# Splitting fp32 TensorE products of 128 outputs into two column tiles of 64 outputs

### What is the reference?

```python
# layer 1 conditioning: a GRU over 128 steps, state (8, 128)
z = jax.nn.sigmoid(xzt + h @ U_z + vz)
r = jax.nn.sigmoid(xrt + h @ U_r + vr)
hh = jnp.tanh(xht + r * h @ U + vh)
h_new = (1.0 - z) * h + z * hh
...
# layers 1 and 2, mixture of 8 experts (128 -> 512 -> 128), all experts for all tokens
h = jax.nn.gelu(jnp.einsum('bsd,edf->bsef', x, W1) + b1, approximate=False)
all_out = jnp.einsum('bsef,efd->bsed', h, W2) + b2
...
# layer 3 conditioning: a plain recurrence over 128 steps, state (8, 128)
next_h = jnp.tanh(xw_t + prev_h @ Wh)
...
# layer 3, mixture of 12: first products, gelu, second products
```

### What was edited?

Each recurrent product (GRU gates, GRU candidate, plain recurrence) and each second product of layers 1 and 2 becomes two products: outputs 0 to 63 with weight columns 0 to 63, and outputs 64 to 127 with weight columns 64 to 127. Both stream the same moving operand and write the same columns of the same PSUM bank on different partitions. Signals stay on the last product. The projections, all of layer 0's expert products and all of layer 3's expert products stay whole.

```diff
+TILE_M = 64
...
+            def thin(bank, cols, w, rhs):
+
+                for col in range(0, P, TILE_M):
+                    last = mm(bank[at(col, TILE_M), cols], w[:, at(col, TILE_M)], rhs, False, False, True)
+                return last
+
...
                 for g in (1, 0):
-                    mm((ZR, HH)[g][:, at(step % CT * B, B)], gru_u[:, g, :], h, False, False, True).then_inc(gru_zr, 1)
+                    thin((ZR, HH)[g], at(step % CT * B, B), gru_u[:, g, :], h).then_inc(gru_zr, 1)
...
-                mm(HH[:, at(N + step % CT * B, B)], gru_u[:, 2, :], rh[:, :], False, False, True).then_inc(gru_hh, 1)
+                thin(HH, at(N + step % CT * B, B), gru_u[:, 2, :], rh[:, :]).then_inc(gru_hh, 1)
...
-                mm(ZR[:, at(step % CT * B, B)], rnn_w[:, 1, :], h3[:, at(step * B, B)], False, False, True).then_inc(rnn_pre, 1)
+                thin(ZR, at(step % CT * B, B), rnn_w[:, 1, :], h3[:, at(step * B, B)]).then_inc(rnn_pre, 1)
...
-                    last = mm(Y[j % 2][:, cols], w[:, q, :], gated[:, n % 4, at(h * N, N)], q == 0, q == Q - 1)
+                    for col in range(0, P, TILE_M):
+                        last = mm(Y[j % 2][at(col, TILE_M), cols], w[:, q, at(col, TILE_M)], gated[:, n % 4, at(h * N, N)],
+                                  q == 0, q == Q - 1)
```

### What did one profiled run look like?

How to read it: one execution, slowest core, us unless ns; L and a number is a source line. 1 busy time by engine, 2 the same in 40 slices (tenths; PEclk the granted TensorE clock), 3 DMA queues, 4 the chain that set the end, 5 groups by cost and what they waited for, 6 DMA issues and landing times.

```text
span 597.6 us, 11463 instructions
## 1 busy us (share of the span) xinstructions
PE 586.4 (98%) x4002; PEld 540.9 (91%) x4002; DVE 336.0 (56%) x1070; ACT 287.3 (48%) x955; POOL 137.6 (23%) x468
## 2 busy tenths in 40 slices
PE   8989999999999999999999999999999999999997
PEld 8779888899999999999999999989999899898996
DVE  3784645764554354454644555379795763775414
ACT  2466655655655455555555566666733323312210
POOL 3236233212222222222222220000211321312410
PEclk9999999999999999999999999999999999999999
DMA  9999900002001111001020021380503002002000
GB/s 251 310 318 130 79 5 1 2 2 72 1 1 32 43 36 38 1 5 68 5 69 2 0 73 69 75 141 2 177 1 107 6 6 108 4 6 106 10 0 10
DMA packets 55315, 35.45 MB, mean 59 GB/s; under 512 B 29993, under 2 KB 48985, under 8 KB 54745
## 3 DMA queue, kind: packets, MB, share of 16 engines
q1 hardware_dynamic: 52848, 33.93, 24.1%
q10 hardware_dynamic: 2408, 0.78, 0.7%
HBM read 34.06 MB, written 0.64 MB: 58 GB/s over the span
## 4 chain that ended last, share of the span: by engine, by line
PE 88%; DVE 7%; issue 2%; ACT 2%; POOL 1%; DVEq 0%; POOLq 0%
PE Y L1597 36%; PE U L1597 33%; PE ZR L1597 8%; PE HH L1597 8%; PE M L1597 3%; DVE acc_a L976 2%; DVE cmp_a L968 0%; ACT L816 0%; PE M L1613 0%; DVE rh L976 0%; DVE h L1077 0%; ACT cand_keep L781 0%; DVE acc_b L976 0%; DVE l_x_lo L968 0%; DVE h_gru L1060 0%
## 5 line engine op out<-in xcount | busy, mean ns | idle before, releaser
L803 ACT ACTIVATE gated<-U,b1T 128x256 f32<-128x256 f32 x256 | 106.7, 472 | 0.0
L1597 PE MATMUL U<-l_x_hi,l_up_hi 128*128 128x256 f32 x256 | 83.4, 326 | 0.0
L1060 DVE TENSOR_TENSOR_SCAN h_gru<-blend,cand_keep 128x16 f32<-128x16 f32 x128 | 25.2, 197 | 96.4 <-ACT cand_keep L781 83.5
L685 POOL TENSOR_SCALAR blend<-zr_s 128x8 f32<-128x8 f32 x128 | 26.5, 207 | 216.7 <-ACT zr_s L777 216.7
L785 ACT ACTIVATE h<-ZR,rnn_b 128x8 f32<-128x8 f32 x128 | 34.3, 268 | 78.5 <-PE ZR L1597 76.9
L1597 PE MATMUL U<-l_x_lo,l_up_hi 128*128 128x256 f32 x256 | 72.0, 281 | 0.0
L1597 PE MATMUL U<-l_x_hi,l_up_lo 128*128 128x256 f32 x256 | 71.6, 280 | 0.0
L1597 PE MATMUL Y<-gated,l_dn 128*128 128x256 f32 x256 | 69.6, 396 | 0.0
L781 ACT ACTIVATE cand_keep<-HH 128x8 f32<-128x8 f32 x128 | 22.9, 179 | 91.9 <-PE HH L1597 91.7
L1597 PE MATMUL U<-scaled_hi,l_up_hi 128*128 128x256 f32 x192 | 57.5, 299 | 0.0
L1597 PE MATMUL U<-scaled_lo,l_up_hi 128*128 128x256 f32 x192 | 54.2, 282 | 0.0
(11 more groups left out here) (280 smaller groups left out, 1363.0 us busy)
## 6 DMA issues: line engine op xcount, KB each, us to landing
l_bc<-dw SPq DMA_DIRECT2D x4, 1536.0 KB, 6.3
stage<-L_ffn_W_dram SPq DMA_DIRECT2D x4, 768.0 KB, 15.4
w_raw<-L_ffn_W_dram SPq DMA_DIRECT2D x12, 256.0 KB, 5.5
l_bc<-dmix SPq DMA_DIRECT2D x9, 256.0 KB, 3.8
l_bc<-dmix SPq DMA_DIRECT2D x3, 768.0 KB, 5.2
l_up_raw<-L_ffn_W_dram SPq DMA_DIRECT2D x1, 2048.0 KB, 11.7
l_up_raw<-L_ffn_w_dram SPq DMA_DIRECT2D x1, 2048.0 KB, 13.4
l_weighted<-dmix SPq DMA_DIRECT2D x3, 512.0 KB, 4.7
```

Of the source, the lines that this page charges most:

```text
L685: nc.gpsimd.tensor_scalar(z_part, zr_s[:, 0, :], 0.5, 0.5, ALU.mult, ALU.add)
L803: last = nc.scalar.activation(gated[:, n % 4, h * N:(h + 1) * N], U[n % 2][:, h * N:(h + 1) * N], ACT.Gelu, bias=b1T[:, col:col + 1])
L1060: v.tensor_tensor_scan(out=h_gru[:, at(step % CT * 2 * B, 2 * B)], data0=blend[:, :], data1=cand_keep[:, :], initial=0.0, op0=ALU.mult, op ...
L1597: return nc.tensor.matmul(out, lhsT, rhs, start=start, stop=stop, skip_group_check=shared)
```

### What were the times without the change?

| what | before |
|---|---|
| median of 3 runs | 599.26 us (597.58 to 600.04) |
| span of the profiled execution | 597.6 us |
| its granted TensorE clock, mean | 1.000 |
| PE busy | 586.4 us, 98% of the span |
| PE weight loads busy | 540.9 us, 91% |
| DVE, ACT, POOL busy | 336.0, 287.3, 137.6 us |
| share of the chain that ended last | PE 88%, DVE 7%, issue 2% |
| that chain by line | Y 36%, U 33%, ZR 8%, HH 8% |

### What happened to the run time?

The kernel now needs 3.4% more time.

With the change the kernel takes 618.52 us (618.02 to 620.92) against 598.42 us before, each the median of four runs. The ratio is 1.0345 with an interval of 1.0316 to 1.0374, so it is slower by 20 us. The granted clock is 1.000 in both profiles.

A forecast was written before the change was run, and what follows sets the result against it. The prediction took TensorE, busy over 99% in both windows of layers 1 and 2, to bound the kernel. It summed 599 + 15 (second products) + 20 (turns) = 634 us, with a range of 585 to 715 us.

The forecast's parts named there:

- 256 turns in and out of tiled work: Across layers 0 to 3, TensorE changes between whole-array and tiled work 256 times each way, at 0.08 us, adding 20 us.
- nothing for the recurrent products: The thin recurrent products, 512 in all, were taken as even when split, adding no time.
- half of a matmul's tail: At each turn into tiled work, TensorE waits 0.08 us of the 0.16 us a matmul runs beyond its slot.
- The five slots for four: In 128 second-product groups of layers 1 and 2, four slots become about five: up to 30 us, 15 us taken.
- The strongest way to the other side: Tiles overlap fully, turns are free; recurrent products fall from 0.14 to 0.07 us, ending near 565 to 575 us; faster: 0.20.
- a turn from fp32 to F32R: Before the change, switching data type was said to space the first two projections by 0.20 us instead of 0.12.

### Why was the prediction right in direction and size, and where its steps missed?

The prediction was 634 us, made of 15 us for a worse overlap inside the split second products, 20 us for 256 turns in and out of tiled work, and nothing for the recurrent products. The kernel took 618.52 us, 20 us more than before. The sign held and the time lies in the range, at little more than half of the forecast loss, but none of the three terms came out for the reason given. That the turns were priced at 20 us and the whole loss is 20 us is luck: the turns cost far more, and products that were held to be even paid most of it back.

**The main cause is the turn between whole-array and tiled work, about 0.27 us for a pair of turns, on an engine that has no slack.** TensorE is busy 98% of the span before and after, and the chain that ended last is 88% TensorE. The same small split product (8 columns) cost 34.5 us more in 128 places in the middle of whole-array work than in 128 places beside tiled work (668.71 against 634.21 us), with the same number of matmuls; that is the 0.27 us. (A whole product costs nearly the same in both: 0.21 us in the middle places, and 0.22 us by the starts for a second gate product directly behind the first.) With a whole product in the middle places the kernel took 644.91 us, 23.8 us less than with the split one, 0.19 us per place. This is the net price of splitting one product that stands alone: a pair of turns, less about 0.09 us by which a split thin product is cheaper than a whole one (15.7 us for 128 in tiled work, 26.4 us for 128 whole ones). The Trainium skill's page TensorEngine Tiling (Array Packing), section Tiling Modes, says that "Changing tiling mode (not just tile) drains the TensorE". The trace agrees that the new tiling waits: the first tiled load starts 0.21 us after the start of the last whole matmul, where a whole load starts with it. By the trace's recorded ends the wait isn't quite a full drain, as the load starts 0.07 us before the end of that matmul (0.28 us long), in 259 of 283 ways in and 279 of 283 ways out.

**The turn was mis-sized per place.** The prediction took 0.08 us for a pair, half of a matmul's tail for the way in, and held the way out to be hidden. For the way in that was near: 0.21 us to the first split product where it was 0.12 us. The way out is what it had wrong. In layer 3 the whole product behind a split one starts 0.22 us after it, against 0.14 us before, though the split one is the cheaper product, and the next spacing is 0.02 us wider. A step there with its two turns took 0.18 us more than the whole step, and with only these 64 steps made whole again the kernel took 608.04 us, 10.5 us less. The count was near too: the prediction had 256 stretches of tiled work, the trace has 283, as sums and logits interrupt some stretches in layers 1 and 2.

**The five slots for four were wrong.** The prediction held that only neighbours of different tiles overlap, and charged 15 us. The mean and count of layer 2's second products, half of all, in the change's groups of instructions:

```profile
L1598 PE MATMUL Y<-gated,l_dn 128*64 128x256 f32 x512 | 67.9, 387 | 0.0
```

Before, the same group was 256 matmuls with 69.6 us busy and a mean of 396 ns. Twice as many matmuls of nearly the same length fit into slightly less busy time, so they run side by side. A window of the change's timeline that ends inside the group, at 311.1 us, shows two matmuls within 0.41 us, each nearly that long:

```profile
311.00 0.41 PE L1598 MATMUL Y<-gated,l_dn_first 128*64 128x256 f32 x2
```

Eight matmuls take 0.89 us (311.00 to 311.89), where four whole ones took 0.95 us. The term is not plus 15 us but about minus 5: over the 117 groups that are directly followed by a recurrent product, the mean fell from 0.938 to 0.896 us, and 128 x 0.04 = 5 us. Even this isn't won by the second products. The next pairs of the same group, in two narrow windows:

```profile
311.24 0.60 PE L1598 MATMUL Y<-gated,l_dn_first 128*64 128x256 f32 x4
311.46 0.39 PE L1598 MATMUL Y<-gated,l_dn_first 128*64 128x256 f32 x2
```

A pair has the slot of one whole matmul, 0.22 us in both kernels. Only the first spacing shrank, from 0.30 us before to 0.24 us (311.00 to 311.24), and that is the one behind the thin candidate product. The same page of the Trainium skill, same section, says "Different tiles can execute LdWeights and Matmul in parallel"; the trace agrees (512 matmuls in 67.9 us, 256 in 69.6).

**The recurrent products were not even, they gained.** From the first gate product to the second it is 0.09 us, where it was 0.14 us, and from the second gate to the projection 0.20 us instead of 0.22 us with the turn out included. An extra split product in tiled work cost 0.12 us, a whole one 0.21 us. The likely reason is the loads: those of 64 weight columns last about 135 ns and those of 128 about 190 ns, and two of the short ones run side by side; no run varied the loads alone. This gain pays for most turns in the stage with the GRU. In an unbroken unit the candidate, the second products and both gates form one tiled stretch, with three thin products for one turn in and one out, and 76 such stretches of the trace took 0.02 us less than before (their median). The stage grew by 2.3 us of 232.7. In layer 3 a stretch is one product long and its one gain doesn't pay: 11.4 of the 21.5 us between the two spans.

The two prices together give the size, as an estimate: 283 stretches at 0.27 us are 76 us, and 512 split thin products that are 0.09 us (by the kernels' times) to 0.10 us (by the starts) cheaper give back 46 to 51 us. That leaves 25 to 30 us, and 20 us were measured.

**The partial versions show where splitting belongs.** With the second products left whole the kernel took 647.49 us, since each unit then turned twice; with the recurrent products left whole it took 625.55 us. The full change is better than either, because it joins them to one stretch. It isn't the best of the split kernels: with only layer 3's steps whole it took 608.04 us. All of them are slower than no split at all.

**The strongest way to the other side** was that loads and matmuls of the two tiles overlap fully and that turns are free. Its first half came true, its second didn't. In its numbers the recurrent product was to fall from 0.14 to 0.07 us, a gain of 36 us over 512 products; the trace has 0.09 us between the gates within a tiled stretch, and with what a thin product adds to the spacing behind it counted in, the gain was 0.09 us per product. (Its sum, 599 less 36, is 563 us, not 565 to 575, and both are outside the stated range of 585 to 715.) The prediction also read the 0.20 us between the first two projections behind a thin product as a turn from fp32 to F32R. The same 0.08 us of widening stands between fp32 products (0.30 us against 0.22 us), so it doesn't come from the data type.

What stays open is how the pair divides, and how it varies. The kernels give the pair; the way in and the way out are only read from starts (0.09 and 0.08 us in layer 3, net of the product's gain), and depend on the neighbours: with only the second products split, a pair cost 0.21 us per unit net of all gains, by the kernel's time. The estimate of 25 to 30 us is 5 to 10 us high for that reason or another. No run isolates layer 0, or the places in layers 1 and 2 where sums, logits and other whole products interrupt a tiled stretch.

### What carries over to other kernels?

Splitting a product into column tiles has a price per change between tiled and whole-array work, here about 0.27 us per pair, and hardly one per matmul. Count the tiled stretches, not the tiled products: extend a stretch over everything that stands beside it, and leave a product that stands alone whole. A thin product (8 columns here) got about 0.09 us cheaper by being split, so three of them in one stretch about won back their turns, and one didn't. The wide products (256 columns) won nothing.

### What did the runs show of the hardware that had not been expected?

- Two fp32 products with the same moving data in different column tiles ran side by side though each comes as two matmuls and one product was issued whole before the other: eight matmuls of 256 columns in 0.89 us, four slots of 0.22 us.
- The new tiling waits for almost all of the old work: its first load starts 0.07 us before the recorded end of the last matmul in the old tiling, in 259 of 283 ways in and 279 of 283 ways out.
- A thin whole product costs more than the distance to its neighbour shows, as it also widens the spacing behind it by 0.08 us. A whole fp32 product of 8 columns in the middle of F32R products cost 0.21 us (26.4 us for 128), where the distance to the next start is 0.14 us. It shows no price of the data type: a second gate product, directly behind another fp32 product, costs 0.22 us.
- A whole fp32 product right behind tiled work is slow beyond its start: with only the second products split, the first whole gate product behind them held TensorE for 0.24 us until the next product, instead of 0.14 us.
